# Own buffers for the first batch's tiles and the key slices, value bias between evictions, and casting transfers for half of a weight

### What is the reference?

```python
x = x + attn(layernorm(x))   # channel attention, see below
x = x + ffn(layernorm(x))
# attn(x): h = layernorm(x) * norm_w + norm_b;  qkv = h @ qkv_w.T + qkv_b
#   w = softmax(einsum('ncq,nck->nqk', q, k / sqrt(2048)), axis=2)      # 1024 x 1024, over features
#   a = einsum('nqk,nck->ncq', w, v);  return a @ proj_w.T + proj_b + x
# ffn(x): h = round8(x @ w1 + b1); h = round8(piecewise_linear_gelu(h)); return round8(h @ w2 + b2)
#   w1 is 1024 x 4096, w2 is 4096 x 1024; round8 rounds to multiples of 2^-8
```

### Which lines change?

The first batch's sixteen token tiles go to sixteen buffers `xin` that lie in the areas of `zt`, `wv` and `t1m`, unused until later, and all are requested at the start. The key slices go to eight buffers `wkin` over the first eight `xin`, each requested when its tile was normalised. The ring of six carries the weights and the second batch. The query weights are cast on GpSimd, between two parts of its running sum of the tiles. The value slices are loaded ahead of the projection slices, and `bias_v` of five of them stands between the last evictions of `t1`. Transposing loads of the first batch are asked for in two groups ahead of the second batch's stores. The second sixteen slices of `w2` are loaded by GpSimd itself with DMAs that cast to bfloat16; two are issued ahead of the feed-forward loop, the others one for each of its first steps. The diff, cut to its core:

```diff
@@ -130,6 +118,8 @@
         eb = [sb(f"eb{i}", [128, 1024], BF16, OFF_EZ + 2048 * i) for i in range(2)]
         z2b = [sb(f"z2b{i}", [128, 1024], BF16, OFF_EZ + 2048 * i) for i in range(2)]
         ring = [sb(f"ring{i}", [128, 1024], F32, OFF_RING + 4096 * i) for i in range(6)]
+        xin = [sb(f"xin{i}", [128, 1024], F32, (OFF_ZT if i < 8 else OFF_WV - 32768) + 4096 * i) for i in range(16)]
+        wkin = [sb(f"wkin{i}", [128, 1024], F32, OFF_ZT + 4096 * i) for i in range(8)]
         rbb = sb("rbb", [128, 1024], F32, OFF_RB)
         b2b = sb("b2b", [128, 1024], F32, OFF_RB)
         nwb = sb("nwb", [128, 1024], F32, OFF_NW)
@@ -273,41 +260,40 @@
             def x_tile(g):
                 return xs[128 * g:128 * (g + 1), :]
 
-            for t in range(6):
-                load(x_pos(t), x_tile(t))
+            for t in range(16):
+                s.dma_start(out=xin[t][:], in_=x_tile(t)).then_inc(d_xin[t], 16)
+            for j in range(6):
+                load(U_WQ + j, wq_h[j])
+            s.dma_start(out=nwb[:], in_=nwb_h).then_inc(S["d_nwb"], 16)
             for dst, src in ((ident[:], ident_h), (cols[:], cols_h), (c2[:], c2_h)):
                 s.dma_start(out=dst, in_=src).then_inc(S["d_const"], 16)
-            for t in range(6, 16):
-                load(x_pos(t), x_tile(t))
-                if t in (7, 9, 11, 13):
-                    load(q_pos((t - 7) // 2), wq_h[(t - 7) // 2])
-                if t == 10:
-                    s.dma_start(out=nwb[:], in_=nwb_h).then_inc(S["d_nwb"], 16)
-            for j in range(4, 8):
-                load(q_pos(j), wq_h[j])
+            for j in range(6, 8):
+                load(U_WQ + j, wq_h[j])
             for j in range(8):
-                load(U_WK + j, wk_h[j])
+                s.wait_ge(S["a_z"], j + 1)
+                s.dma_start(out=wkin[j][:], in_=wk_h[j]).then_inc(d_wkin[j], 16)
+            s.dma_start(out=nbb[:], in_=nbb_h).then_inc(S["d_nbb"], 16)
+            for j in range(6):
+                load(U_WV + j, wv_h[j])
             s.dma_start(out=bq2[:], in_=bq2_h).then_inc(S["d_rows"], 16)
             s.dma_start(out=bk2[:], in_=bk2_h).then_inc(S["d_rows"], 16)
             for t in range(16):
                 s.wait_ge(S["a_z"], t + 1)
                 store_z(t)
-            s.dma_start(out=nbb[:], in_=nbb_h).then_inc(S["d_nbb"], 16)
+            for j in range(6, 8):
+                load(U_WV + j, wv_h[j])
             s.dma_start(out=rbb[:], in_=pbb_h).then_inc(S["d_pb"], 16)
-            for j in range(6):
+            for j in range(8):
                 load(U_P + j, p_h[j])
-            for j in range(6, 8):
-                load(U_P + j, p_h[j])
-            for j in range(8):
-                load(U_WV + j, wv_h[j])
+            s.wait_ge(S["a_wk"], 8)
+            s.wait_ge(S["d_zst"], 256)
+            load_zt(0, range(2))
             for t in range(6):
                 load(U_X1 + t, x_tile(16 + t))
-            s.wait_ge(S["d_zst"], 256)
+            load_zt(0, range(2, 8))
             for t in range(16):
                 s.wait_ge(S["a_z"], 16 + t + 1)
                 store_z(16 + t)
-                if t % 2 == 0:
-                    load_zt(0, [t // 2])
                 if t < 10:
                     load(U_X1 + t + 6, x_tile(16 + t + 6))
                 else:
@@ -351,13 +337,9 @@
             for m in range(6):
                 load(U_O[1] + m, x_tile(16 + m))
             out_stores(1)
-            for k in range(6):
-                load(U_W2B + k, w2_h[16 + k])
             s.wait_ge(S["g_rb"], 32)
             s.dma_start(out=b2b[:], in_=b2b_h).then_inc(S["d_b2"], 16)
-            for k in range(6, 16):
-                load(U_W2B + k, w2_h[16 + k])
-            s.wait_ge(S["g_w2"], 32)
+            s.wait_ge(S["a_tl"], 32)
             for i in range(4):
                 s.wait_ge(d_x1st[i], 128)
             for i in range(2):
@@ -646,8 +628,10 @@
 
             def first_half(c, ft):
                 t.wait_ge(S["a_i"], 32 * c + ft + 1)
-                if c == 0:
+                if c == 0 and ft < 16:
                     t.wait_ge(S["g_w2"], ft + 1)
+                elif c == 0 and ft % 4 == 0:
+                    t.wait_ge(d_w2[ft // 4 - 4], 64)
                 for tt in range(4):
                     if ft == 0 and c >= 1:
                         t.wait_ge(S["v_u"], 8 * (c - 1) + tt + 1)
@@ -716,11 +700,16 @@
             v.memset(ones[:], 1.0).then_inc(S["v_set"], 1)
 
             def stats(g, u):
-                landed(v, u)
+                if g < 16:
+                    v.wait_ge(d_xin[g], 16)
+                    src = xin[g]
+                else:
+                    landed(v, u)
+                    src = ring[u % 6]
                 if g >= 2:
                     v.wait_ge(S["v_st"], g - 1)
                 for h in range(2):
-                    v.bn_stats(out=bn[g % 2][:, h, :], in_=ring[u % 6][:, 512 * h:512 * (h + 1)]
+                    v.bn_stats(out=bn[g % 2][:, h, :], in_=src[:, 512 * h:512 * (h + 1)]
                                ).then_inc(S["v_bn"], 1)
                 v.wait_ge(S["v_bn"], 2 * g + 2)
                 v.bn_aggr(out=mv[:, g, :], in_=bn[g % 2][:]).then_inc(S["v_st"], 1)
@@ -812,6 +801,8 @@
                 landed(v, u)
                 if j == 0:
                     v.wait_ge(S["d_nbb"], 16)
+                else:
+                    v.wait_ge(S["v_bv"], j)
                 v.scalar_tensor_tensor(out=junk[:], in0=ring[u % 6][:], scalar=1.0, in1=nbb[:], op0=ALU.mult,
                                        op1=ALU.mult, accum_out=bvn[:, j:j + 1]).then_inc(S["v_bv"], 1)
 
@@ -879,22 +870,29 @@
                     x1_stats(16 * b + m)
                 x1_scale(16 * b + 15)
 
-            for g in range(17):
+            stats(0, 0)
+            finish_stats(0)
+            for g in range(1, 17):
                 if g < 16:
-                    stats(g, x_pos(g))
-                if g >= 1:
+                    stats(g, 0)
+                if g >= 2:
                     finish_stats(g - 1)
             for k in (0, 1, 2, 3, 4, 5, 6, 7, 8):
                 gram_evict(0, k)
             for i in range(1, 12, 2):
                 t1_evict(0, i)
             columns(0, XB[0][3])
-            for i in (13, 15):
-                t1_evict(0, i)
+            bias_v(0)
+            t1_evict(0, 13)
+            bias_v(1)
+            bias_v(2)
+            t1_evict(0, 15)
+            bias_v(3)
+            bias_v(4)
             residual_scales(0)
             rows(0)
             for qt in range(8):
-                softmax_tile(0, qt, lambda: bias_v(qt))
+                softmax_tile(0, qt, lambda: bias_v(qt + 5) if qt < 3 else None)
             bias_v_rows()
             for i in range(8):
                 m_evict(0, 2 * i + 1)
@@ -1142,28 +1145,26 @@
                         hidden(0)
                     std2(16 * b + m)
 
-            def cast(dst, u, sem):
-                landed(a, u)
-                a.activation(out=dst, in_=ring[u % 6][:], func=AF.Copy, scale=1.0).then_inc(S[sem], 1)
-
-            for g in range(17):
+            def cast_wk(j):
+                a.wait_ge(d_wkin[j], 16)
+                a.activation(out=wk[:, j, :], in_=wkin[j][:], func=AF.Copy, scale=1.0).then_inc(S["a_wk"], 1)
+
+            std(0)
+            normalise(0, 0)
+            for g in range(1, 17):
                 if g < 16:
                     std(g)
-                if g >= 1:
-                    normalise(g - 1, x_pos(g - 1))
-                if g in (8, 10, 12, 14):
-                    cast(wq[:, (g - 8) // 2, :], q_pos((g - 8) // 2), "a_wq")
-            for j in range(4, 8):
-                cast(wq[:, j, :], q_pos(j), "a_wq")
+                if g >= 2:
+                    normalise(g - 1, 0)
             std_residual(0)
             for j in range(7, 0, -1):
                 mirror(0, j)
                 if j % 2:
                     t1_evict(0, 7 - j)
+                    cast_wk((7 - j) // 2)
             for i in range(8, 16, 2):
                 t1_evict(0, i)
-                cast(wk[:, i - 8, :], U_WK + i - 8, "a_wk")
-                cast(wk[:, i - 7, :], U_WK + i - 7, "a_wk")
+                cast_wk(i // 2)
             exponentials(0)
             for i in range(8):
                 m_evict(0, 2 * i)
@@ -1235,12 +1234,15 @@
                     if m + 2 < 16:
                         add_row(b, m + 2)
 
-            accumulate(0)
+            accumulate(0, range(7))
+            for j in range(8):
+                cast(wq[:, j, :], U_WQ + j, "g_wq")
+            accumulate(0, range(7, 15))
+            for j in range(8):
+                cast(wv[:, j, :], U_WV + j, "g_wv")
             for j in range(8):
                 cast(pw[:, j, :], U_P + j, "g_p")
-            for j in range(8):
-                cast(wv[:, j, :], U_WV + j, "g_wv")
-            accumulate(1)
+            accumulate(1, range(15))
             out_stage(0)
```

(64 more changed lines are left out.)

### What does the profiler show before the change?

One profiled execution on the slowest core, in us unless ns is written; L12 is line 12 of the kernel. 1 busy time (PEld: TensorE's weight loads), 2 busy tenths in 40 slices (PEclk: granted clock), 3 DMA queues, 4 the chain that ended last, 5 costly groups with the idle time before them and its releaser, 6 DMA issues.

```text
span 1414.9 us, 22191 instructions; the slowest of 8 cores (1403.1 to 1414.9 us)
## 1 busy us (share of the span) xinstructions
PE 1339.9 (95%) x6232; PEld 604.1 (43%) x6232; DVE 913.9 (65%) x1664; ACT 807.5 (57%) x1303; POOL 618.9 (44%) x435
## 2 busy tenths in 40 slices
PE   5896998999999977799999999999999999999998
PEld 3342444444444433344444444444444444444443
DVE  5525884562425779999567667667667667667664
ACT  5531452361215666666666666666666666666660
POOL 0715254341546655544444444444444444444440
PEclk9898999999999999999999999999999999999999
DMA  9777596669998952221031122112014014002103
GB/s 256 207 221 240 144 269 205 208 227 191 327 284 309 322 200 70 64 64 61 16 75 46 30 57 64 31 38 83 16 40 95 16 26 109 16 16 75 31 16 97
DMA packets 124540, 171.93 MB, mean 122 GB/s; under 512 B 74620, under 2 KB 74620, under 8 KB 124420
## 3 DMA queue, kind: packets, MB, share of 16 engines
q1 hardware_dynamic: 124420, 170.52, 42.0%
HBM read 103.38 MB, written 50.33 MB: 109 GB/s over the span
## 4 chain that ended last, share of the span: by engine, by line
PE 75%; DVE 6%; DMA 5%; SPq 4%; issue 4%; ACT 4%; POOL 2%; DVEq 0%; ACTq 0%; POOLq 0%
PE pf L643 26%; PE pf L671 15%; PE pf L656 14%; PE pf L531 5%; PE pf L452 3%; PE pf L424 3%; PE pf L395 2%; SPq L264 2%; DVE rbits L955 2%; PE pf L480 2%; DMA ring<-xs 2%; PE pf L520 1%; POOL gb L1259 1%; SPq L260 1%; DMA z2scr<-z2b 1%
## 5 line engine op out<-in xcount | busy, mean ns | idle before, releaser
L1259 POOL TENSOR_TENSOR gb<-gb,ga 128x512 f32<-128x512 f32 x256 | 379.7, 1483 | 482.5 <-ACT gb L1115 482.5
L1107 ACT ACTIVATE kb<-pf,b1x 128x512 int32<-128x512 f32 x256 | 175.1, 684 | 232.5 <-PE pf L643 232.5
L940 DVE TENSOR_SCALAR rbits<-kb 128x512 int32<-128x512 int32 x256 | 123.0, 480 | 241.2 <-ACT kb L1107 234.4
L656 PE MATMUL pf<-w,yt 128*128 128x512 bf16 x1024 | 258.2, 381 | 9.9 <-ACT yt L1123 7.3
L643 PE MATMUL pf<-z2cmA,w 128*128 128x512 bf16 x1024 | 245.7, 385 | 14.9 <-ACT kb L1107 14.9
L671 PE MATMUL pf<-w,yt 128*128 128x512 bf16 x1024 | 252.3, 379 | 0.0
L643 PE MATMUL pf<-z2cmB,w 128*128 128x512 bf16 x1024 | 243.4, 381 | 0.0
L955 DVE SCALAR_TENSOR_TENSOR rbits<-ga,gb 128x512 int32<-128x512 f32 x256 | 199.6, 780 | 0.5
L1123 ACT ACTIVATE yt<-rbits 128x512 bf16<-128x512 int32 x256 | 159.2, 622 | 58.4 <-DVE rbits L955 58.4
L1115 ACT ACTIVATE gb<-kb,c 128x512 f32<-128x512 int32 x256 | 181.8, 710 | 0.0
L950 DVE SCALAR_TENSOR_TENSOR gb<-rbits,gb 128x512 f32<-128x512 int32 x256 | 178.8, 699 | 1.3 <-POOL gb L1259 1.2
(11 more groups left out here) (93 smaller groups left out, 1112.8 us busy)
## 6 DMA issues: line engine op xcount, KB each, us to landing
ring<-xs SPq DMA_DIRECT2D x64, 512.0 KB, 5.8
ring<-w_h SPq DMA_DIRECT2D x64, 512.0 KB, 8.3
x1scr<-xo SPq DMA_DIRECT2D x32, 512.0 KB, 3.4
xh<-x1scr SPq DMA_DIRECT2D x64, 256.0 KB, 3.4
ys<-xh SPq DMA_DIRECT2D x64, 256.0 KB, 2.3
zscr<-Z SPq DMA_DIRECT2D x32, 256.0 KB, 5.7
z2scr<-z2b SPq DMA_DIRECT2D x32, 256.0 KB, 3.1
ring<-wq_h SPq DMA_DIRECT2D x8, 512.0 KB, 5.9
```

Source lines behind the costliest of these rows:

```text
L656: mm = t.matmul(bank(tt), y_tile(c, ft, tt), w2[:, ft, 0:512], start=(ft == 0), stop=(ft == 31))
L940: v.tensor_scalar(out=rbits[n % 4][:], in0=kb[n % 3][:], scalar1=63, scalar2=None, op0=ALU.bitwise_and).then_inc(S["v_bits"], 1)
L1107: a.activation(out=kb[n % 3][:], in_=bank(h_bank(n)), func=AF.Identity, bias=b1x[:, n % 32:n % 32 + 1], scale=256.0).then_inc(S["a_k"], 1)
L1259: g_.tensor_tensor(out=gb[n % 2][:], in0=gb[n % 2][:], in1=ga[n % 2][:], op=ALU.subtract).then_inc(S["g_d"], 1)
```

### How fast was the old version?

| | |
|---|---|
| three runs | 1408.48, 1416.67, 1543.06 us, median 1416.67 |
| profiled execution | 1416.43 us, its slowest core spans 1414.9 us |
| TensorE busy | 1339.9 us, 95% |
| VectorE, ScalarE, GpSimd busy | 65%, 57%, 44% |
| stretch 0 to 20, 20 to 40 us | 236, 284 GB/s moved |
| first product `t1` starts | 61.2 us |
| first batch's out stage starts | 223.3 us |
| TensorE busy 240 to 320 / 760 to 1400 us | 80.0 of 80 / 640.0 of 640 us |

### What did the forecast say?

TensorE was taken to set the end, being busy nearly all the time after 240 us. Savings of 20 us net up to the out stage and 5 us at the feed-forward start took 1416 to 1391 us, range 1376 to 1410.

### Did it help?

New time over old: 0.968, so faster.

The changed kernel takes 1367.96 us (median of four runs, 1364.45 to 1369.1). Against the kernel before, measured on the same chip, the ratio is 0.968 with an interval of 0.9624 to 0.9736: 3.2% faster.

What follows compares the result with a forecast made beforehand.

Steps and rivals of the forecast that it cites:

- The second product 11 us earlier, from ring to own tile buffers: First load-bound stretch: with sixteen own buffers all tiles are requested at once; second product starts near 50 instead of 61.2 us.
- 13 us more by loading values ahead of projections and folding their bias between evictions: Wait until 118 us for projection slices and first value slice: values first, folded in between evictions, win 13 us more.
- 5 to 9 us from transposed tiles, less 10 us given back by their block: Out stage: 5 to 9 us of waiting for transposed tiles won; 10 us taken back for transposes ahead of second-batch tiles.
- The reserve for moving 48 MB in 195 us: Second-batch loads: 48 MB must pass in some 195 us at the rate seen, part of the reason for taking 10 us back.
- 5 us from casting transfers: Feed-forward start, 505 to 586 us: sixteen casting transfers replace GpSimd's casts, issue estimated near 1.1 us each; gain 5 us.
- The tail cannot hide the gains, as TensorE bounds it: Rest of the kernel: a longer span cannot hide the rest of the gain, since everything behind is TensorE-bound; no size given.

### Why the forecast had the right sign and too small a size

Forecast were 25 us less, measured about 47, and 1368.0 us lie below the forecast range of 1376 to 1410. The main cause: one queue, SyncE's, issues nearly all transfers in program order, and each load that waited there for a ring buffer held back everything behind it. Buffers of their own for tiles and key slices, with earlier casts of the latter, let the queue run on. With the eight key slices alone put back in the ring, and cast later, the kernel took 1375.5 us instead of 1368.0, and with the old order of the later slices as well 1382 to 1384 us. The second cause, independent of it, is GpSimd's work in the feed-forward loop: with the sixteen casts put back the kernel took 1380.7 us. Step by step:

- **The second product 11 us earlier, from ring to own tile buffers.** Measured 12.1 us (61.1 to 49.0). Right in size, and the wait that it named did go: VectorE waited for tiles for 15.3 us before and 4.9 after. But the limit of six tiles was not itself the shortage: with own buffers and only six tiles ahead that wait was 5.5 us, and yet the product started at 54.5 to 58.3 us, because the constants behind the tiles in the same queue came late. Whether taking the query slices out of the tiles' ring or their casts off ScalarE did it was not tried apart.
- **13 us more by loading values ahead of projections and folding their bias between evictions.** This step failed in its cause, and its size was met by luck. The way from the second to the fifth product shrank by 14.2 us (86.1 to 71.9), as forecast; but with the old order and all bias back in the softmax it was 71.8 us. With the key slices back in the ring and cast late it was 76.0 to 79.2 us in the new order and 86.4 to 88.3 in the old. The gain is what was done with the key slices; buffers and earlier casts were not tried apart. The prediction followed the chain of waits to the value slices that landed at 118 us and stopped there; one more question, why they were asked for so late, led to the queue: its seventh key slice waited 22.9 us for the first to be cast, while the DMA share was 0.15 from 60 to 80 us. Both rows were in the trace before.
- **5 to 9 us from transposed tiles, less 10 us given back by their block.** The return was over-sized and is not general. The wait for transposed tiles is gone on all cores, and spreading the transposes out again cost 8 to 9 us of time. Against that, the block made the second Gram product start 4 to 7 us later on cores 1, 2, 5 and 7, and no later on cores 0, 3, 4 and 6. From the fifth product to the feed-forward part the slowest cores gained 5.4 us (343.8 to 338.4) and core 0 10.0 (341.5 to 331.5); a loss of 1 to 5 was forecast. The reserve for moving 48 MB in 195 us was not needed: the changed kernel moved 265 GB/s in its first 195 us, some 52 MB, where the kernel before had moved 219 with its nearly idle stretch from 60 to 80 us.
- **5 us from casting transfers.** This is the term that was most mis-sized: 15.6 us (923.9 to 908.3 from the first feed-forward product to the end). Two errors. An issue on GpSimd was taken as dear as a cast of 1.1 us; it measured 0.57 us (533 to 749 ns, sixteen of them), while the casts in this loop took 1.3 us on average. And what such work costs was set by whether it ended before the next subtraction was wanted: a step of the loop, one slice of 128 hidden features, went from 3.60 to 3.08 us. That is the pace that the loop also has behind the casts before, and behind the issues after, so the issues cost nothing. The step behind the casts could have been read in the trace before: interpolations (VectorE's last operation of a step) at 597.36, 603.52 and 609.69 us, two steps apart, against 21.6 us for six steps ahead of that.
- **The tail cannot hide the gains, as TensorE bounds it.** Right: the 31.7 us won up to the feed-forward part all lasted.

The granted clock moved with the waits. Before, it was 0.89 and 0.77 from 100 to 140 us and 0.92 from 505 to 586, where TensorE stood still again and again; after, it is 1.00 in the stretches that answer to these. With the casts put back and nothing else it was 0.92 again. The sum counted idle time alone, and a wait can cost more than that: before, the first sixteen score products behind the wait that ended at 124.6 us took 5.81 us at a granted clock of 0.61, the next sixteen 3.56 us at 1.00. It need not: in the first steps of the feed-forward part the chain of waits holds no piece of TensorE in either kernel, so there the low clock came with the longer step and did not make it.

Open are three things: which part of the tiles' new buffers gave the first 12.1 us, whether earlier casts of the key slices would have done without their own buffers, and why the block of transposes was through the queue some 5 us later on one of each two neighbouring cores.

### What carries over to other kernels?

When a stage waits for a load, look at the queue that issued it before touching the order: find when the issue went out, what it stood behind, and whether the links were idle meanwhile. A small ring shared with a stream that is used up late blocks everything behind it. Here buffers in areas not yet in use, with earlier casts, freed the queue, and a new order of the loads added nothing to that. A foreign task on an engine in a tight loop should be priced by the loop's pace with and without it, which the same trace often shows a little later.

### What did the runs show of the hardware?

- Issuing a casting transfer of 128 x 1024 float32 to bfloat16 held GpSimd for 0.57 us, and the data landed 3.7 to 7.3 us later. The Trainium skill, "SBUF — State Buffer", section "A bandwidth-pool intuition that's wrong (but worth ruling out)", says that such a transfer, about 620 ns alone, takes about 3100 ns beside a copy on VectorE, since GpSimd cannot write its descriptors while VectorE holds the ports that the two share. No run here shows GpSimd held so long: none of sixteen issues took over 0.75 us, with VectorE busy for 70.3 of 81 us, though not with copies.
- An operation of VectorE with two inputs gets longer beside GpSimd's subtraction. Two interpolations of the changed kernel, the first beside it and the second alone:

```profile
476.79 1.38 POOL L1268 TENSOR_TENSOR gb<-gb,ga 128x512 f32<-128x512 f32 x1 [0.44 <-ACT gb L1118]
476.96 1.75 DVE L953 SCALAR_TENSOR_TENSOR rbits<-ga,gb 128x512 int32<-128x512 f32 x1
...
479.91 0.68 DVE L953 SCALAR_TENSOR_TENSOR rbits<-ga,gb 128x512 int32<-128x512 f32 x1
```

  The Trainium skill, "SBUF — State Buffer", section "SBUF: two separate sides", says that of such a pair, if both read SBUF, the one that starts first holds the shared ports for its whole instruction and the other stands. The trace agrees roughly: the interpolation starts 0.17 us behind the subtraction and takes 1.75 us instead of 0.68, and 1.21 us of that lie beside it.
